# 64 experts' up-weights resident and copied by register address; the next group's projections on all units

## The edit

In L1f all 64 experts' keys are loaded once at the start of the stage, beside the values. The loads of keys in each chunk go; instead VectorE reads the chunk's four addresses from the table and copies four blocks of 128 x 128 from the resident keys into a ring of three, two chunks ahead. The row buffer is freed by the transposes instead of the up-products. To make room, the weights of later stages are placed and loaded only after L1f, within the next stage.

In L3x the 12 projections of the next group go to the units as (0, 1), none, (2, 3), 4, (5, 6), 7, (8, 9), (10, 11); the context has two buffers.

```diff
-    loads.append(weight("L3_xattn_Wq", [128, 512]))
-    loads.append(weight("L3_xattn_Wkv", [128, 1024]))
-    loads.append(weight("L3_xattn_Wout", [128, 4, 128]))
...
-    for n, shape in (("L2_ffn_WiT", [128, 8, 128]),
-                     ("L2_ffn_Wo", [128, 8, D]), ("L3_ffn_w1T", [128, 512]), ("L3_ffn_w2T", [128, 512])):
-        loads.append(weight(n, shape))
...
+LAST_ONLY = (("L2_ffn_WiT", [128, 8, 128]), ("L2_ffn_Wo", [128, 8, D]), ("L3_ffn_w1T", [128, 512]), ("L3_ffn_w2T", [128, 512]),
+             ("L3_xattn_Wq", [128, 512]), ("L3_xattn_Wkv", [128, 1024]), ("L3_xattn_Wout", [128, 4, 128]))
...
     for t, src in p.later:
         sp.dma_start(t[:], src).then_inc(w_in.sem, 16)
-    sp.wait_ge(w_in.sem, 16 * len(p.later))
+    w_in.base += 16 * len(p.later)
+    sp.wait_ge(w_in.sem, w_in.base)
     p.later = []
...
-    LOADS = 8
+    LOADS, K_RING = 8, 3
...
-    loaded = p.plan(**{f"block_loaded_{i}": 16 * (1 + PER_CHUNK) * len(range(i, HALVES * CHUNKS, X_RING)) for i in range(X_RING)})
+    loaded = p.plan(**{f"block_loaded_{i}": 16 * len(range(i, HALVES * CHUNKS, X_RING)) for i in range(X_RING)})
...
-    prep, weights_in = p.plan(stage_prepared=0, expert_weights_in=16 * LOADS)
...
-        x_in, w_in = t("x_in", [128, X_RING, GT]), t("w_in", [128, X_RING, PER_CHUNK, 128])
-        values_w = t("values_w", [128, E * 128])
+        x_in, keys = t("x_in", [128, X_RING, GT]), t("keys", [128, K_RING, PER_CHUNK, 128])
+        keys_w, values_w = t("keys_w", [128, E * 128]), t("values_w", [128, E * 128])
...
         with nc.Block(no_gpsimd_drain=True) as block:
             @block.sync
             def _(sp):
-                column = [sp.alloc_register(f"{name}_column_{k}") for k in range(PER_CHUNK)]
-
                 for i in range(LOADS):
                     part = slice(i * E * 128 // LOADS, (i + 1) * E * 128 // LOADS)
+                    sp.dma_start(keys_w[:, part], ins["L1_ffn_keys"][:, part]).then_inc(weights_in.sem, 16)
                     sp.dma_start(values_w[:, part], ins["L1_ffn_values"][:, part]).then_inc(weights_in.sem, 16)
 
                 def load(h, c):
                     n = h * CHUNKS + c
                     sp.dma_start(x_in[:, n % X_RING, :], xs[h][c * 512:(c + 1) * 512, :].rearrange("(p k) d -> p (k d)", k=PER_CHUNK))\
                         .then_inc(loaded[n % X_RING].sem, 16)
-                    sp.load(column, table[0:1, h, PER_CHUNK * c:PER_CHUNK * (c + 1)])
-                    for k in range(PER_CHUNK):
-                        first = sp.snap(column[k], min_val=0, max_val=(E - 1) * 128)
-                        sp.dma_start(w_in[:, n % X_RING, k, :], ins["L1_ffn_keys"][:, ds(first, 128)]).then_inc(loaded[n % X_RING].sem, 16)
 
                 for h in range(HALVES):
-                    sp.wait_ge(*once(table_ready, h + 1))
                     sp.wait_ge(*once(scattered[h], 16 * HB * K))
                     for c in range(CHUNKS):
                         n = h * CHUNKS + c
                         if n >= X_RING:
-                            sp.wait_ge(*once(up_psum, n - X_RING + 1))
+                            sp.wait_ge(*once(turned, n - X_RING + 1))
                         load(h, c)
...
                 def turn(n):
                     pe.load(column[n % 3], table[0:1, n // CHUNKS, PER_CHUNK * (n % CHUNKS):PER_CHUNK * (n % CHUNKS + 1)])
-                    pe.wait_ge(*once(loaded[n % X_RING], 16 * (1 + PER_CHUNK) * (n // X_RING + 1)))
+                    pe.wait_ge(*once(loaded[n % X_RING], 16 * (n // X_RING + 1)))
                     if n >= 2:
                         pe.wait_ge(*once(xT_ready, n - 1))
...
                 def up(n):
                     pe.wait_ge(*once(xT_ready, n + 1))
+                    pe.wait_ge(*once(keys_ready, n + 1))
                     if n >= 2:
                         pe.wait_ge(*once(relu_ready, n - 1))
                     for k in range(PER_CHUNK):
-                        last = mm(H_BANK[n % 2][:, batch(k)], lhsT=w_in[:, n % X_RING, k, :], rhs=xT[:, n % T_RING, batch(k)], start=True, stop=True)
+                        last = mm(H_BANK[n % 2][:, batch(k)], lhsT=keys[:, n % K_RING, k, :], rhs=xT[:, n % T_RING, batch(k)], start=True, stop=True)
                     last.then_inc(up_psum.sem, 1)
...
                 pe.wait_ge(*once(table_ready, HALVES))
-                pe.wait_ge(*once(weights_in, 16 * LOADS))
+                pe.wait_ge(*once(weights_in, 32 * LOADS))
...
+                column = [dve.alloc_register(f"{name}_keys_{k}") for k in range(PER_CHUNK)]
+
+                def take_keys(n):
+
+                    if n >= K_RING:
+                        dve.wait_ge(*once(up_psum, n - K_RING + 1))
+                    dve.load(column, table[0:1, n // CHUNKS, PER_CHUNK * (n % CHUNKS):PER_CHUNK * (n % CHUNKS + 1)])
+                    for k in range(PER_CHUNK):
+                        first = dve.snap(column[k], min_val=0, max_val=(E - 1) * 128)
+                        last = v.tensor_copy(keys[:, n % K_RING, k, :], keys_w[:, ds(first, 128)])
+                    last.then_inc(keys_ready.sem, 1)
...
+                dve.wait_ge(*once(table_ready, HALVES))
+                dve.wait_ge(*once(weights_in, 32 * LOADS))
+                for n in range(K_RING - 1):
+                    take_keys(n)
                 for c in range(CHUNKS):
+                    take_keys(c + K_RING - 1)
                     copy_y(c)
                 for c in range(CHUNKS):
+                    if c + K_RING - 1 < CHUNKS:
+                        take_keys(CHUNKS + c + K_RING - 1)
                     copy_y(CHUNKS + c)
                     if c % 2:
                         add_rows(c // 2)
...
         with nc.Block(no_gpsimd_drain=True) as block:
+            @block.sync
+            def _(sp):
+                load_later(p, sp)
...
+    (ctx_in_even, ctx_in_odd, mask_in, xn_ready, xnT_psum, xnT_ready, projected, even_ready, odd_ready, named, order_psum,
-        ctx_in=16, mask_in=16, xn_ready=G, xnT_psum=1, xnT_ready=1, projection_psum=PROJECTIONS,
+        ctx_in_even=8, ctx_in_odd=8, mask_in=16, xn_ready=G, xnT_psum=1, xnT_ready=1, projection_psum=PROJECTIONS,
...
-        ctxT, mask = t("ctxT", [128, GT]), t("mask", [128, GT], I32)
+        ctxT, mask = t("ctxT", [128, 2, GT]), t("mask", [128, GT], I32)
...
+        WITH_UNIT = ((0, 1), (), (2, 3), (4,), (5, 6), (7,), (8, 9), (10, 11))
+
         def place(a, n):
 
             return (kT, qT, vv)[n // CH][:, a, n % CH, :]
@@ -2761,14 +2776,13 @@
         with nc.Block(no_gpsimd_drain=True) as block:
             @block.sync
             def _(sp):
-                def load(g):
-                    sp.dma_start(ctxT[:], ins["ctx_T"][:, ds(g * GT, GT)]).then_inc(ctx_in.sem, 16)
-                    sp.dma_start(mask[:], ins["visible"][:, ds(g * GT, GT)]).then_inc(mask_in.sem, 16)
-                load(0)
-                with sp.Fori(1, NG) as g:
-                    sp.wait_ge(*projected.at(g - 1, PROJECTIONS))
-                    sp.wait_ge(*named.at(g - 1, 1))
-                    load(g)
+                for g in range(NG):
+                    if g >= 2:
+                        sp.wait_ge(*projected.at(g - 2, PROJECTIONS))
+                    sp.dma_start(ctxT[:, g % 2, :], ins["ctx_T"][:, g * GT:(g + 1) * GT])                        .then_inc((ctx_in_odd if g % 2 else ctx_in_even).sem, 16)
+                    if g:
+                        sp.wait_ge(*named.at(g - 1, 1))
+                    sp.dma_start(mask[:], ins["visible"][:, g * GT:(g + 1) * GT]).then_inc(mask_in.sem, 16)
...
                 def front(g, a, u, first):
 
                     if u == 1:
-                        if not first:
-
-                            pe.wait_ge(*even_ready.at(g, 0))
-                            pe.wait_ge(*odd_ready.at(g, 0))
+                        pe.wait_ge(*even_ready.at(g, 1))
+                        pe.wait_ge(*odd_ready.at(g, 1))
                         transpose_xn(p, pe, g, xn, xn_ready, F_BANK[0], xnT_psum)
                         pe.wait_ge(*named.at(g, 1))
                         for b in range(G):
                             last = mm(F_BANK[1][:, batch(b)], lhsT=named_bf[:, batch(b)], rhs=order[:], start=True, stop=True)
                         last.then_inc(order_psum.sem, 1)
-                    for n in range(2 * (u - 2), 2 * (u - 2) + 2) if u >= 2 else ():
+                    for n in WITH_UNIT[u]:
                         if n == 0:
+                            pe.wait_ge(*(ctx_in_odd.at(g, 8) if a else ctx_in_even.at(g, 16)))
+                        if n == 2:
                             pe.wait_ge(*xnT_ready.at(g, 1))
-                            pe.wait_ge(*ctx_in.at(g, 16))
-                        elif n == 1:
+                        elif n == 3:
                             pe.wait_ge(*bias_ready.at(g, 1))
-                        else:
+                        elif not (first and n < 2):
```

(27 more changed lines are left out.)

## The computation

```python
x = x + L1_ffn(layernorm(x), expert_sel, keys, values)   # stage L1f
...
    sel = sigmoid(xf @ expert_sel.T)              # 4096 rows, 64 experts
    sel_val, sel_idx = top_k(sel, 4)              # four experts a row
    h = einsum('nd,kde->nke', xf, keys)           # up: 128 -> 128 for each expert
    scores = relu(h) * gates[:, :, None]
    out = einsum('nke,kev->nv', scores, values)   # down: 128 -> 128
...
x = x + L3_xattn(layernorm(x), ctx, ln_w, ln_b, Wq, Wkv, Wout, mask, 5)   # stage L3x
    # each row attends, with 8 heads of 64, to its first 5 context rows named by the mask
    q = layer_norm(x, ln_w, ln_b) @ Wq * 64 ** -0.5
    k, v = split(ctx @ Wkv)
    attn = softmax(q k^T + mask) ; out = (attn v) @ Wout
```

## Where the time went without the edit

| what | value |
|---|---|
| time, median of 3 runs | 2822.7 us (2821.81 to 2828.4) |
| the profiled execution's own time, and its span | 2819.19 us, 2817.5 us |
| mean granted TensorE clock | 0.908 of full speed |
| busy over the span: PE, DVE, ACT, POOL | 2232.0, 2047.1, 1560.2, 804.2 us |
| 1010 to 1194 us (L1f before its loop): PE, DVE, POOL busy | 80.81, 117.09, 76.78 us |
| 1194 to 1395 us (the loop): PE, DVE, ACT busy; DMA share | 153.18, 69.73, 73.22 us; 0.89 |
| 1395 to 1480 us (after the loop): PE, DVE, POOL busy | 0.00, 27.90, 61.36 us |
| 2385 to 2690 us (L3x): PE, DVE, ACT busy | 270.23, 191.17, 169.94 us |

### Its profile

The page is one execution under the profiler, slowest core; times in us unless marked ns, Lnnn a source line. Parts: engine busy times, 40 slices in busy tenths (PEclk is TensorE's granted clock), DMA queues, the critical chain, the costliest instruction groups (busy, mean ns, idle before and its releaser), DMA issues. The chain is left out here.

```text
span 2817.5 us, 58974 instructions
## 1 busy us (share of the span) xinstructions
PE 2232.0 (79%) x16936; PEld 1422.0 (50%) x16940; DVE 2047.1 (73%) x6284; ACT 1560.2 (55%) x6701; POOL 804.2 (29%) x1100
## 2 busy tenths in 40 slices
PE   5999899989999964277508887998868887999845
PEld 2555455557765653277504444555435554566634
DVE  6888799988876768323436667887978887566677
ACT  4777566653333331033207996777457776556557
POOL 2111322300000003764576652211445543000022
PEclk9999899999998965599958999999989999999967
DMA  6400100000000012398710000000000000000000
GB/s 196 177 1 1 35 24 23 11 1 1 0 1 1 0 60 82 98 289 270 228 51 2 1 1 24 16 23 1 1 1 2 2 1 8 16 16 15 8 8 23
DMA packets 94208, 121.08 MB, mean 43 GB/s; under 512 B 15696, under 2 KB 52112, under 8 KB 93712
## 3 DMA queue, kind: packets, MB, share of 16 engines
q1 hardware_dynamic: 76560, 84.87, 9.4%
q0 software_dynamic: 8192, 16.79, 2.1%
q10 hardware_dynamic: 9216, 16.78, 1.6%
HBM read 74.35 MB, written 44.04 MB: 42 GB/s over the span
## 5 line engine op out<-in xcount | busy, mean ns | idle before, releaser
L746 ACT ACTIVATE L3a_probs<-L3a_scored,L3a_nmax 128x128 f32<-128x128 f32 x512 | 198.9, 390 | 80.8 <-POOL L3a_nmax L571 79.2
L1228 ACT ACTIVATE L0x_probs<-bank,L0x_nmax 128x128 f32<-128x128 f32 x512 | 179.8, 377 | 85.8 <-DVE L0x_nmax L1256 85.0
L1228 ACT ACTIVATE L0a_probs<-bank,L0a_nmax 128x128 f32<-128x128 f32 x512 | 179.8, 378 | 58.7 <-DVE L0a_nmax L1262 54.4
L1228 ACT ACTIVATE L2x_probs<-bank,L2x_nmax 128x128 f32<-128x128 f32 x512 | 179.8, 379 | 56.0 <-DVE L2x_nmax L1262 53.7
L2611 ACT ACTIVATE L2a_probs<-bank,L2a_nmax 128x128 f32<-128x128 f32 x512 | 179.7, 425 | 24.6 <-DVE L2a_nmax L2654 20.4
L617 PE MATMUL bank<-L3a_kmask,L3a_qT 128*128 128x512 f32 x256 | 137.9, 621 | 22.3 <-POOL L3a_kmask L589 22.1
L2073 DVE COPY L1f_y<-bank 128x512 f32<-128x512 f32 x64 | 43.8, 690 | 152.9 <-PE bank L1939 152.9
L2528 POOL TENSOR_TENSOR L2a_vmask<-L2a_v,L2a_temperature 128x512 f32<-128x512 f32 x128 | 130.9, 1044 | 70.9 <-PE bank L2545 64.0
L1861 POOL DMA_INDIRECT L1f_got<-slot_y,L1f_rows x128 | 121.9, 952 | 97.0 <-DMA slot_y<-L1f_y 58.5
L2917 ACT ACTIVATE L3x_probs<-bank,L3x_nmax 128x128 f32<-128x128 f32 x256 | 91.2, 383 | 104.9 <-DVE L3x_nmax L2960 104.9
L1851 POOL DMA_INDIRECT slot_x<-L1f_xn_all,L1f_rows x128 | 123.5, 964 | 79.1 <-DVE L1f_rows L2066 40.4
(11 more groups left out here) (680 smaller groups left out, 6464.0 us busy)
## 6 DMA issues: line engine op xcount, KB each, us to landing
slot_x<-zeros SPq DMA_DIRECT2D x64, 256.0 KB, 3.4
L1f_x_in<-slot_x SPq DMA_DIRECT2D x64, 256.0 KB
L1f_w_in<-L_ffn_keys SPq DMA_DIRECT2D x256, 64.0 KB
slot_y<-L1f_y ACTq DMA_DIRECT2D x64, 256.0 KB
L1f_values_w<-L_ffn_values SPq DMA_DIRECT2D x8, 512.0 KB, 6.3
x_res<-x SPq DMA_DIRECT2D x4, 512.0 KB, 6.5
w_L_ffn_W<-L_ffn_W SPq DMA_DIRECT2D x2, 1024.0 KB, 8.9
L0x_ctxT<-ctx_T SPq DMA_DIRECT2D x8, 256.0 KB, 3.1
```

Of the source, the lines that this page charges most:

```text
L746: done = nc.scalar.activation(probs[:, u % 4, batch(c)], src[:, batch(c)], ACT.Exp, bias=nmax[:, b, h:h + 1], accum_out=rsum[:, b, h:h + 1])
L1228: done = nc.scalar.activation(probs[:, u % 4, batch(c)], S_BANK[j][:, batch(c)], ACT.Exp, bias=nmax[:, b, h:h + 1], accum_out=rsum[:, b, h ...
```

## Forecast, written ahead of the run

It took the DMA engines' load to bound the L1f loop before, TensorE or VectorE after. 2822.7 - 31 (L1f) - 10 (L3x) = 2782 us, range 2764 to 2806 us 8 times in 10.

## Timing with the edit

The edit saved 1.7% of the run time.

The changed kernel takes 2776.7 us (median of 4 runs, 2771.0 to 2779.3), the kernel before on the same chip 2824.1 us: 47.4 us less, a ratio of 0.983 with a 95% interval of 0.982 to 0.985.

What follows compares the result with a forecast made beforehand.

Steps and rivals of the forecast that it cites:

- the sum: Whole kernel: 2822.7 us less 31 for the L1f loop and 10 for L3x gives 2782 us.
- What bounded the loop: L1f loop before: DMA engines 0.90 busy, 768 KB a chunk; without 256 KB of keys, TensorE bounds at about 2.4 us.
- The first half of the loop: L1f loop, first 32 chunks: VectorE has room for key copies, 2.45 us a chunk, 22 us saved.
- The second half: L1f loop, last 32 chunks: VectorE, already busy 1.3 us a chunk, makes it 2.85 us, 9 us saved.
- The attention over supporting rows: L3x: two projections fill TensorE's 1.87 us hole in each group's first pair; 13 us at most, 10 taken.
- The way to the other side: L1f: serial address reads on VectorE, 3.4 then 4.0 us a chunk, kernel near 2848 us; chance of slower 0.05.
- The deferred weights: Later stages' weights load under the stage after L1f, off the path: nothing gained or lost.

## Review

### Why the prediction was right, and where its steps were not

The time forecast was 2782 us (2764 to 2806); 2776.7 was measured. The main cause is the one that the sum rests on, the end of the key loads in each chunk of the 64-expert stage (L1f): with the attention over supporting rows (L3x) as before the kernel took 2790.3 us against 2822.3, 32.0 of the 47.4 us (with the deferred weights), and 29.3 of them lie in L1f. What the key loads cost was SyncE's time to issue them and to read their addresses, 3.20 us a round on average where the loop took 3.14 a chunk; the prediction held the DMA engines for the bound. So the outcome was met and its reason was wrong. That the total came so close is in part luck: in the profiles L1f gave 27.2 us where the sum has 31, 7.9 of them at the loop's start, which the sum leaves out, and L3x 13.1 where it has 10.

**What bounded the loop.** The prediction took the DMA engines' load for the bound: 0.90 busy, 768 KB a chunk, of which the change takes 256 KB. The runs showed SyncE's issue instead. In the kernel before it goes round in 2.88 us a chunk undisturbed (rows 0.42, a pause of 0.51 with the address read, four key loads 1.90), 3.20 on average, and waits for TensorE 2.2 us in the whole loop. With fixed key addresses, the same number of loads and the same bytes, the loop fell from 198.1 to 170.8 us, at 322 instead of 278 GB/s; with half of the key bytes but slower issues it rose to 233.9 us at a DMA share of 0.65. The forecast came out because the change removes both, the bytes and the issues. The rows that the prediction used could not tell the two apart, since SyncE's queue is not among them. The Trainium skill, in "Perfetto Trace Analysis", section "What 'DMA-bound' means", names this case apart from busy DMA engines: the issuing sequencer's track is solid with DMA slices. The trace before agrees for the most part: 2.32 of an undisturbed round's 2.88 us are issue, nearly all of the rest is the pause with the address read, and the queue would have told it in advance. "DMA: Bandwidth & Descriptors" of the Trainium skill, section "Issuing engines are not separate DMA queues", calls the issue time usually small against the transfer; here it was not: a round of 3.20 us stood against transfers that the same engines took in 2.7 us a chunk with fixed addresses (170.8 us / 63), and the measurement decides.

**The first half of the loop.** Forecast: 2.45 us a chunk and 22 us saved. TensorE did better, 2.22 us a chunk with no idle time in 44.6 us, but the half saved 16.4 us (100.5 to 84.1). It ran into the second half's rows: GpSimd's scatter ended no sooner than before (1259.6 us, 1256.0 before, in a stage that began 3.1 us later), and TensorE stood for 10.74 us. The gain was given back to a wait that the prediction did not look for.

**The second half.** Forecast: 2.85 us a chunk by VectorE, 9 us saved. Between its stops the loop did run at that pace (2.82 us from the 35th y copy on, 81.8 us / 29), but 4.0 us were saved. The mis-sized term is the comparison: the 3.14 us a chunk of before is a mean over the loop with its stops, and the same stretch ran at 2.87 us there (83.3 us / 29). The cause that was named, key copies beside the row sums on VectorE, is right in kind, though it is their order and not their time: a key ring of four buffers instead of three took 11 us off this half, with the kernel at 2762.4 us, and leaving its key copies out altogether took 11.8 us off.

**Fill and tail.** Not in the sum: the loop's first y copy comes 7.9 us sooner after the first load. TensorE's first chunks waited for key loads in the kernel before; that one load and not five stands before each chunk is the likely reason. The tail of gathers stays (+1.0 us).

**The attention over supporting rows.** Forecast: 10 of at most 13 us, from TensorE's hole of 1.87 us in the first pair of units of each group. With this part alone the kernel got 13.4 us faster, and in the changed kernel TensorE's busy share there rose from 63.85 of 68 us to 64.39 of 65. The 10 us are what the holes were worth: with the old code of this stage and no fall of the clock in its full groups it took 262.9 us, with the new code 252.9. The rest was not in the sum: in the kernel before the granted clock fell for 4 to 5 us behind the hole in two of the groups (0.57 and 0.68), and in the changed kernel it stayed at 1.00 in these groups. It stayed there too with L1f changed and the holes left in, so the holes alone do not explain the fall, and its cause stays open.

**The way to the other side.** The prediction's rival was that address reads in series with VectorE's copies make a chunk cost 3.4 to 4.0 us there. This did not happen: four copies take 0.63 us together in steady state, and the read shows as 0.2 to 0.5 us, in room that VectorE had in the first half.

**The deferred weights.** Forecast: nothing. One later stage with unchanged code, the latent attention of layer 3, took 283.9 to 285.1 us in the four kernels that had them and 287.4 to 288.7 in the four that had not. This is too small to tell in the total, and the reason stays open.

### What to carry to other kernels

Before a busy DMA share is called the bound, look at the issuing engine's own queue: if it goes from one issue to the next without waiting, as here, taking out an address read can be worth 27 us of a loop of 198, while loads of half the bytes, slower to issue, made it 36 us longer. A pace read as a mean over a loop mixes its stops with its steady state; size each stretch against the same stretch. And when work is put on an engine that takes its instructions in order, as VectorE does here, what stands ahead of it can matter more than its own time: here one buffer more was worth about 14 us.

### What the runs showed of the hardware

A load of 64 rows of 512 bytes took longer to issue than one of 128 rows: 0.61 us against 0.48 us in the loop, and the load of rows in the same queue 0.59 against 0.42 us. In the loop of the kernel before, the pause with the read of four addresses into registers ahead of a DMA issue is about 0.50 us in many rounds, up to 1.2 in others and 0.65 on average; without the read it is 0.04 us. In that loop the DMA engines showed a share of 0.89 at 278 GB/s while they were not the limit; with the read taken out they reached 0.99 at 322 GB/s. A hole of 1.87 us in TensorE's work in L3x was followed in one group by 5.3 us at a granted clock of 0.68, one of 1.88 us in another group by 4.0 us at 0.57, and those of the other groups by no such fall. The two stops of the changed loop, of 10.74 and 7.07 us, show 0.89 and 0.92 over their stretches.
